# Issuing the loads of the first x and of W1 on ScalarE's DMA queue in a two-layer graph kernel

**Profile.** How to read it: one execution, slowest core, us unless ns; L and a number is a source line. 1 busy time by engine, 2 the same in 40 slices (tenths; PEclk the granted TensorE clock), 3 DMA queues, 4 the chain that set the end, 5 groups by cost and what they waited for, 6 DMA issues and landing times.

```text
span 437.2 us, 9780 instructions
## 1 busy us (share of the span) xinstructions
PE 423.7 (97%) x3228; PEld 402.6 (92%) x3228; DVE 386.7 (88%) x1085; ACT 339.4 (78%) x838; POOL 354.7 (81%) x524
## 2 busy tenths in 40 slices
PE   6899999999999999999999999999999999999993
PEld 6789999999999999999999999999999999999983
DVE  1869889998999899999999999999999998999995
ACT  5686876869788788778778877877887887877754
POOL 2478767898888889888888988888898888796874
PEclk9999999999999999999999999999999999999998
DMA  7734121223222233311223332122332222110012
GB/s 227 195 75 97 27 54 42 62 62 102 49 56 76 86 85 85 84 51 46 78 78 84 84 82 53 46 78 78 84 84 62 84 61 63 48 38 19 31 49 72
DMA packets 62190, 31.92 MB, mean 73 GB/s; under 512 B 35792, under 2 KB 61520, under 8 KB 62160
## 3 DMA queue, kind: packets, MB, share of 16 engines
q1 hardware_dynamic: 62160, 31.54, 26.8%
HBM read 19.33 MB, written 8.39 MB: 63 GB/s over the span
## 4 chain that ended last, share of the span: by engine, by line
PE 90%; DVE 4%; DMA 2%; ACT 1%; SPq 1%; issue 1%; POOL 0%; POOLq 0%; DVEq 0%
PE ps L2793 84%; PE ps L2872 3%; PE ps L2880 3%; DMA x<-in_L_gnn_beta_dram 1%; DMA HTb<-Hb 1%; DVE out_t L1798 1%; DVE z L1849 0%; DVE z L1857 0%; DVE a_pre L1792 0%; SPq L220 0%; DVE Glo L1853 0%; PE ps L2848 0%; SPq L190 0%; ACT HT L973 0%; DVE xd L1914 0%
## 5 line engine op out<-in xcount | busy, mean ns | idle before, releaser
L461 POOL TENSOR_TENSOR res<-x,a_pre 128x512 f32<-128x512 f32 x31 | 40.1, 1294 | 12.6 <-ACT a_pre L1063 12.4
L441 POOL TENSOR_TENSOR hwlo<-hw,hwhi 128x512 fp32r<-128x512 f32 x31 | 40.2, 1295 | 7.7 <-ACT hwhi L1040 7.7
L419 POOL TENSOR_TENSOR xlo<-x_t,xhi 128x512 fp32r<-128x512 f32 x32 | 41.7, 1303 | 1.2 <-ACT xhi L999 1.2
L457 POOL TENSOR_TENSOR xdlo<-xd,xdhi 128x512 fp32r<-128x512 f32 x31 | 40.3, 1300 | 1.9 <-ACT xdhi L1055 1.9
L433 POOL TENSOR_TENSOR xb<-x_t,b_b 128x512 f32<-128x512 f32 x32 | 41.6, 1299 | 0.0
L2793 PE MATMUL ps<-Ghi,vlo 128*128 128x256 f32 x256 | 40.8, 282 | 0.0
L2793 PE MATMUL ps<-Glo,vhi 128*128 128x256 f32 x256 | 40.8, 282 | 0.0
L2793 PE MATMUL ps<-Ghi,vhi 128*128 128x256 f32 x256 | 40.6, 281 | 0.0
L2793 PE MATMUL ps<-W1hi,uhi 128*128 128x512 f32 x128 | 40.4, 397 | 0.0
L2793 PE MATMUL ps<-W1lo,uhi 128*128 128x512 f32 x128 | 40.3, 396 | 0.0
L2793 PE MATMUL ps<-W1hi,ulo 128*128 128x512 f32 x128 | 40.2, 396 | 0.0
(11 more groups left out here) (173 smaller groups left out, 1560.5 us busy)
## 6 DMA issues: line engine op xcount, KB each, us to landing
adj_t<-in_adj_dram SPq DMA_DIRECT2D x32, 256.0 KB, 2.9
x_t<-in_x_dram SPq DMA_DIRECT2D x32, 256.0 KB, 3.2
out_dram<-out_t SPq DMA_DIRECT2D x31, 256.0 KB, 3.1
wd_t<-in_adj_dram SPq DMA_DIRECT2D x64, 1.0 KB, 2.7
z<-in_L_gnn_W_dram SPq DMA_DIRECT2D x2, 512.0 KB, 5.5
HTb<-Hb SPq DMA_TRANSPOSE x58, 2.4
b_b<-in_L_gnn_b_dram SPq DMA_DIRECT2D x2, 256.0 KB, 7.5
x<-in_L_gnn_gamma_dram SPq DMA_DIRECT2D x1, 256.0 KB, 5.0
```

Source lines behind the costliest of these rows:

```text
L419: nc.gpsimd.tensor_tensor(xlo[:, j2], x_t[:, j], xhi[:, j2].bitcast(F32), ALU.subtract).then_inc(g_x, 1)
L441: nc.gpsimd.tensor_tensor(hwlo[:, j2], hw[:, j2], hwhi[:, j2].bitcast(F32), ALU.subtract).then_inc(g_w, 1)
L457: nc.gpsimd.tensor_tensor(xdlo[:, j2], xd[:, j2], xdhi[:, j2].bitcast(F32), ALU.subtract).then_inc(g_xd, 1)
L461: nc.gpsimd.tensor_tensor(res[:, j2], x1[:, j], th[:, j2], ALU.add).then_inc(g_res, 1)
```

**Timings so far.**

| | before |
|---|---|
| time, median of 3 (lowest to highest) | 439.59 us (439.41 to 441.15) |
| the profiled execution's own time | 439.03 us |
| its span in the profile | 437.2 us |
| TensorE busy | 423.7 us (97%) |
| VectorE / ScalarE / GpSimd busy | 386.7 / 339.4 / 354.7 us |
| mean granted TensorE clock | 0.996 |
| DMA queue that carries the data, share of 16 engines | 26.8% |

**Computes.**

```python
def hypergraph_conv(x, adj, W, b):
    H = (adj != 0).astype(x.dtype)
    w = adj.reshape(N, -1)[:, :C]
    xw = einsum('ncd,hd->nch', x, W)
    Dn = 1 / einsum('nce,ne->nc', H, w)      # 0 where the sum is not positive
    Be = 1 / H.sum(axis=1)
    m = Be[:, :, None] * einsum('nce,nch->neh', H, xw)
    return Dn[:, :, None] * einsum('nce,neh->nch', H, m) + b
...
h = layer_norm(relu(hypergraph_conv(x, adj, W1, b1)), gamma, beta)
x = layernorm(x + hypergraph_conv(h, adj, W2, b2) + x)
...
norm = dinv[:, None] * max(H, eye) * dinv[None, :]
x = layernorm(x + tanh(norm @ (x @ W) + b))
```

**Change tried.** The two loads leave SyncE's program and become the first two instructions of ScalarE's, which issues them on its own queue. Sizes, destinations and semaphores are as before: x of graph 0 is 256 KB and W1 is 512 KB.

```diff
-            def load_w1():
-                sp.dma_start(W1n[:], W1.rearrange("(t p) d -> p t d", p=P)).then_inc(s_w1, 16)
-
...
             load_adj(1, 1)
             load_w2()
             load_gamma_beta()
-            load_x(0, 0)
-            load_w1()
             load_x(1, 1)
             load_w_and_biases()
...
         @block.scalar
         def _(act):
+            act.dma_start(x_t[:, 0], x[0].rearrange("(t p) c -> p t c", p=P)).then_inc(s_x[0], 16)
+            act.dma_start(W1n[:], W1.rearrange("(t p) d -> p t d", p=P)).then_inc(s_w1, 16)
+
```

**Estimate beforehand.** The prediction took the first 15 us to be bound by beta's landing and VectorE's products behind it. From 439.6 us, plus 0.9 for a later beta, minus 0.5 for less overlap, it got 440.0 us, range 438.6 to 441.3 us.

**Outcome.** Change in run time: +0.67%.

The changed kernel takes 442.67 us (median of 6; 441.53 to 443.0) against 439.55 us before (439.37 to 441.15). The ratio is 1.0067, with a 95% interval of 1.0055 to 1.0079: 3 us slower. The profiled execution took 442.39 us with a span of 440.5 us, which is 3.3 us more than the span before.

What follows compares the result with a forecast made beforehand.

Steps and rivals of the forecast that it cites:

- neither of the two loads sets the end there: First 15 us: the chain goes through beta's landing and VectorE's products of W2 with gamma and beta, not x or W1.
- ScalarE's wait of 0.38 us for x: Start of ScalarE: the wait for the first x, 0.38 us; removing it gains nothing while beta ends last.
- adj 1 would land perhaps 0.7 us late: Start: adj 1, which ScalarE already waits for by 1.07 us, lands later by perhaps 0.7 us.
- enough slack of the S product against beta: Start: the S product has slack against beta, so a later adj 1 adds nothing; no size given for the slack.
- the full-rate cost of the bytes: Early loads: 768 KB at 376 GB/s take 2.0 us; half-idle DMA stretches can take about 0.8 us of it.
- beta land 0.9 us later: Start: the remaining transfer can delay beta by up to 1.2 us; 0.9 us expected, all on the chain.
- a gain of 0.5 us: GpSimd's low part of x beside VectorE's second beta product: half of the 1.06 us overlap goes, 0.5 us.
- a shift of the start passes to the end unchanged: Behind the filling TensorE is busy nearly all the time, so the end shifts as much as the start.
- The forecast's way to slower: Start: beta 2.0 us later, adj 0 and 1 delay products, overlap kept, some order loss: 442.0 us; slower by over 0.5%: 0.11.

**Why the prediction was wrong.**

The prediction was 440.0 us in a range of 438.6 to 441.3 us; 442.67 us was measured.

**The main cause.** The kernel is slower because 768 KB of x and W1, which nobody needs before 10 us, now pass through the same 16 DMA engines ahead of adj 1 (the `adj` of graph 1), on which ScalarE and then TensorE wait. By 6.0 us 733 of their 768 rows had started, and 4 of adj 1's 256. ScalarE's sign of adj 1 starts at 7.74 us instead of 5.22 us. Three kernels bear it out. With the two loads moved ahead of adj 1 inside SyncE's one queue, and ScalarE issuing nothing, the kernel was as slow (ratio to the kernel before 1.0070, the change 1.0067): the order of the bytes is enough for such a loss, without a second issuing engine. The equality itself is partly chance, for there adj 1's sign came still later, at 9.39 us, and TensorE's S product ran at full speed. With both loads left early on ScalarE's queue, and only adj 1 issued ahead of the two small `wd` loads in SyncE's, the ratio fell to 1.0012. The kernel before, with adj 1 moved in the same way, has 0.9978, so that the early loads cost 0.34% there and not 0.67%: about half of the loss hangs on adj 1 standing behind `wd` in a queue that the early loads slow down, and half comes with no `wd` in the way. With x alone moved the ratio was 1.001, so by the difference W1 carries most of it.

**The second part, which no term of the sum had.** While it waits for adj 1, TensorE is idle for 2.65 us, and it works on at half speed. Its 29 fillers (matmuls whose results are not used) take 114 ns each instead of 61, the first S product's matmuls 0.63 us for a pair instead of 0.40 us. The granted-clock column of these windows reads 1.00, because the trace's first record of full speed lies only at 17.1 us (6.6 us before); the durations are those of 1.2 GHz. From start to start the fillers are 106 to 107 ns apart, in the kernel before 55 to 57 ns. The Trainium skill, page "TensorE: Matmul & The Clock Gate", section "Wait — 56ns, not 53.3ns?", gives 106.7 ns from start to start for a 128-column matmul at 1.2 GHz and 55.6 ns at 2.4 GHz, and the trace agrees. With the idleness filled by more dummy matmuls the shift fell from 3.30 to 1.95 us at 305 us of the run, and the ratio to 1.0041 (interval 1.0023 to 1.006, against 1.0055 to 1.0079). The size of this part is not settled: in that trace the clock rose at 4.72 us, before the added matmuls began, and the two intervals overlap.

**The sum as it was, from the two traces.** Adj 1's sign is 2.52 us late. GpSimd's low parts of HB took 1.38 and 0.64 us instead of 1.04 and 0.20 us, now beside VectorE's gamma and beta products, and with the smaller steps around them the S product started 3.59 us late. At half speed it ended 4.4 us late. VectorE's beta products used to end behind the S product, and that slack took 1.4 us back: the low part of S started at 16.92 us instead of 13.87 us, 3.05 us late. The 14 fillers behind the S product, at half speed (1.66 us instead of 0.96 us), and the transposes of W1, which had to wait for them, put 0.3 us on top: 3.37 us at the first product with x. TensorE is 97% busy behind it, so 3.3 us reached the end.

**Step by step.**
- That neither of the two loads sets the end there was right, and that ScalarE's wait of 0.38 us for x was worth nothing was right too: it went away, and ScalarE's cast of x ran 2.1 us later.
- That adj 1 would land perhaps 0.7 us late, with enough slack of the S product against beta, is the step that failed. The lateness was 2.52 us at adj 1's sign and 4.4 us at the end of the S product, and the slack 1.4 us. The sum had put the full-rate cost of the bytes, 768 / 376 = 2.0 us, on beta alone, but adj 1 stands further ahead in the queue and meets all of it. It also came out above 2.0 us, for two reasons that the kernels show: with adj 1 ahead of the `wd` loads its sign came 0.80 us earlier, and a load has landed only when its last row has. With both loads early in one queue, 59 of 1280 rows had not started at 7.0 us, and adj 1 landed at 9.36 us.
- The sum let beta land 0.9 us later, all of it on the chain. Beta landed 6.6 us after its issue at 3.80 us instead of 6.03 us, 0.6 us later, and VectorE did not wait for it: its wait was for ScalarE's count, which hangs on adj 1. With adj 1 ahead of the `wd` loads VectorE did wait for beta again, by 1.04 us.
- The sum counted on a gain of 0.5 us, half of what GpSimd's low part of x and a VectorE beta product cost each other. It did not come: the four gamma and beta products added up to 3.6 us instead of 3.8 us, off the chain, and the collision moved to GpSimd's low parts of HB, which are on the new chain.
- That a shift of the start passes to the end unchanged was right: 3.37 us at 18 us, 3.31 us at the last tile.

The forecast's way to slower, at 442.0 us, had beta 2.0 us late and adj 0 and adj 1 delaying the products as well. Its second half is what came; beta was only 0.6 us late, and the slow clock, which it did not have, came on top.

**Which queue the early loads sit in.** The Trainium skill, page "DMA: Bandwidth & Descriptors", section "Issuing engines are not separate DMA queues", says that loads issued by different engines run on the same 16 DMA engines, and that issuing from several only saves issue time. The kernel with both loads early in SyncE's queue agrees in its time (1.0070 beside 1.0067). But the queue did decide when a load was served: issued by ScalarE at 5.3 and 5.8 us, behind a backlog of SyncE's, x and W1 landed 10.5 and 12.5 us later, and the kernel took 445.33 us. There the measurement decides.

**What to carry to other kernels.**

That a load's own queue is empty does not make it free to issue early: ask which load the engines are waiting for first, and what it costs that one to have the new bytes pass ahead, at the full transfer rate and down to its last row. In a pipeline's filling, issue in the order of first need; here both adj loads, the small wd loads, and W2 with gamma and beta come before x and W1. And ask of every longer wait of TensorE what it does to its clock: here the late load was paid once as waiting, and TensorE's matmuls behind the wait were slow as well (114 ns instead of 61 ns).

**What the runs showed of the hardware.**

- Two queues are not served evenly. Between 4.5 and 5.5 us ScalarE's queue started 269 rows and SyncE's 44 pieces of 4 bytes. The other way round, loads put on ScalarE's queue at 5.3 and 5.8 us, behind a backlog in SyncE's, landed 10.5 and 12.5 us after their issue; 4 of their 768 rows had started by 10 us. The Trainium skill, page "DMA: Bandwidth & Descriptors", section "Queues, rings and completion order", says that each DMA engine takes its queues in turn, a packet of several descriptors at a time. From 2.5 to 4 us both queues did advance side by side, but the counts above are far from an even share of rows, and the measurement decides. What sets the share is open; these traces do not record which DMA engine carries a row.
- The last few rows of a load can lag far behind the rest: 9 of 512 rows took 1.5 us more in one kernel, 59 of 1280 held a landing up by about 2 us in another. In the second case they started singly or in pairs every 42 ns, about the 46 ns that the median row takes, which would fit one or two DMA engines finishing behind the others; that is an inference, and why they would is open too.
- The small wd loads are not harmless ahead of a large one: with adj 1 ahead of them the kernel before was itself 0.2% faster (0.9978, 0.9964 to 0.9992), and the changed kernel went from 1.0067 to 1.0012.
- The moment at which TensorE's clock rises is not fixed by the program. All eight traces start the same 34 filler matmuls at 1.97 or 1.98 us, and the first record of full speed lies at 4.72, 5.24, 5.41, 6.28, 6.31, 6.61, 6.73 and, in the changed kernel, 17.13 us. The first three rises fall into these 34 matmuls, where TensorE's work is the same in all eight.
